# Edge attention in units of consecutive edges, edge and fix phases as one loop, dense phases in pairs

## What was changed

A unit of the edge work is now 1000 consecutive edges: partition p of unit u holds edges 1000u + 8p to 1000u + 8p + 7. The index loads are laid out for that, with the neighbours of every partition of every unit, and flags for whole partitions pass through DRAM once (`runs`). The carry is worked out in every unit: the last sums of the partitions are transposed, scanned with the carry of the unit before as the start, and transposed back. With that the fix work follows the edge work of its unit in one loop, one to three units behind, and sums and targets stay in SBUF instead of passing through DRAM. In layers 0 and 2 GpSimd normalizes the edge rows and scatters in the same loop; the centring of these rows goes from GpSimd to VectorE. In the dense phases of layers 0 and 1 two units become one pair of 2048 nodes with 16 consecutive rows per partition: loads, stores and the first layer norm are of the pair, and the centring matmul of both halves is four 64x64 matmuls. The order of work in the loops on ScalarE and VectorE, and the PSUM banks, are set anew for this; the dense phase of layer 2 stays. The core of the diff:

```diff
+PAIRS = UNITS // 2
+PAIR_TAIL = (N - (PAIRS - 1) * 2 * ROWS) // (2 * GP)
...
-PHASES = [(kind, layer) for layer in range(3) for kind in ("dense", "edge", "fix")]
-RAW = [(k, l) for k, l in PHASES if l != 1 and k != "fix"]
+PHASES = [(kind, layer) for layer in range(3) for kind in ("dense", "edge")]
+RAW = [(k, l) for k, l in PHASES if l != 1]
+PAIRED = [("dense", 0), ("dense", 1)]
+AHEAD = 4
...
-        targets = [dram(f"targets{l}", [EUNITS, 128, GP, D]) for l in range(3)]
-        sums = [dram(f"sums{l}", [EUNITS, 128, PW, GP]) for l in range(3)]
+        runs = dram("runs", [1, EUNITS * 128])
...
+            def by_unit(t):
+                return t.rearrange("(u p g) -> p u g", p=EP, g=GP)
+            def columns(t):
+                return t.rearrange("p (u g) -> p u g", g=GP)
+            sp.dma_start(columns(src_i[0:EP, :]), by_unit(src)).then_inc(e_loaded, 16)
+            sp.dma_start(columns(dst_i[0:EP, :]), by_unit(dst)).then_inc(e_loaded, 16)
+            sp.dma_start(prev_i[1:EP, :], by_unit(dst)[0:EP - 1, :, GP - 1]).then_inc(e_loaded, 16)
+            sp.dma_start(prev_i[0:1, 1:EUNITS], by_unit(dst)[EP - 1:EP, 0:EUNITS - 1, GP - 1]).then_inc(e_loaded, 16)
+            sp.dma_start(next_i[0:EP - 1, :], by_unit(dst)[1:EP, :, 0]).then_inc(e_loaded, 16)
+            sp.dma_start(next_i[EP - 1:EP, 0:EUNITS - 1], by_unit(dst)[0:1, 1:EUNITS, 0]).then_inc(e_loaded, 16)
...
+            def scatter(ph, u):
+                w(pool, last(ph).done(ph, u))
+                for g in range(GP):
+                    k = u.n * GP + g
+                    pool.indirect_dma_start(out=result[ph[1]][:, :],
+                                            out_offset=bass.IndirectOffsetOnAxis(ap=sidx[:, k:k + 1], axis=0),
+                                            in_=leaving(ph)[:, u.slot, g, :], in_offset=None,
+                                            bounds_check=N - 1, oob_is_err=False).then_inc(scattered.sems[u.slot], 16)
...
+                    for u in at(-3):
+                        scatter(ph, u)
...
             def whole_sums(ph, u):
                 h, hh = u.slot, HEADS[ph[1]]
-                dve.tensor_copy(CB[:, h, :], head[:, bass.ds(u.n * GP, GP)]).then_inc(heads_copied.sem, 1)
-                w(dve, heads_copied.done(ph, u))
-                w(dve, sums_loaded.done(ph, u))
-                for g in range(GP):
-                    ins = dve.scalar_tensor_tensor(out=T[:, h, 0:D + hh, g], in0=carry[:, 0:D + hh], scalar=CB[:, h, g:g + 1],
-                                                   in1=SIN[:, h, 0:D + hh, g], op0=ALU.mult, op1=ALU.add)
-                ins.then_inc(whole_sums_ready.sem, 1)
+                w(dve, carry_turned.done(ph, u))
+                dve.tensor_tensor(out=CS[:, 0:D + hh, :],
+                                  in0=psA[:, 0:D + hh].unsqueeze(2).to_broadcast([128, D + hh, GP]),
+                                  in1=head[:, u.n * GP:u.n * GP + GP].unsqueeze(1).to_broadcast([128, D + hh, GP]),
+                                  op=ALU.mult).then_inc(carry_spread.sem, 1)
+                w(dve, carry_spread.done(ph, u))
+                dve.tensor_tensor(out=T[:, h, 0:D + hh, :], in0=CS[:, 0:D + hh, :], in1=S[:, h, 0:D + hh, :],
+                                  op=ALU.add).then_inc(whole_sums_ready.sem, 1)
...
-                def go_on(u):
+                def sums_of(u):
                     h = u.slot
                     w(dve, messages_ready.done(ph, u))
                     w(dve, flags_spread.done(ph, u))
-                    dve.scalar_tensor_tensor(out=PAY[:, h, 0:D + hh, 0], in0=S[:, 1 - h, 0:D + hh, GP - 1], scalar=CB[:, h, 0:1],
-                                             in1=PAY[:, h, 0:D + hh, 0], op0=ALU.mult, op1=ALU.add
-                                                 ).then_inc(carried_on.sem, 1)
-                def sums_of(u):
-                    h = u.slot
-                    w(dve, carried_on.done(ph, u))
-                    w(dve, sums_stored.before(ph, u))
                     flat_ = [b[:, h, 0:D + hh, :].rearrange("p c g -> p (c g)") for b in (S, FL, PAY)]
                     dve.tensor_tensor_scan(out=flat_[0], data0=flat_[1], data1=flat_[2], initial=0.0,
                                            op0=ALU.mult, op1=ALU.add).then_inc(sums_ready.sem, 1)
+                def carry_of(u):
+                    w(dve, last_sums_turned.done(ph, u))
+                    if u.n:
+                        w(dve, carry_scanned.done(ph, Unit(u.n - 1)))
+                    at = u.n * EP
+                    first_ = carryT[0:D + hh, at:at + 1] if u.n else 0.0
+                    dve.tensor_tensor_scan(out=carryT[0:D + hh, at + 1:at + EP + 1],
+                                           data0=throughT[0:D + hh, u.n * 128:u.n * 128 + EP], data1=psA[0:D + hh, 0:EP],
+                                           initial=first_, op0=ALU.mult, op1=ALU.add).then_inc(carry_scanned.sem, 1)
                 def body(at):
+                    if ph in FFN:
+                        for u in at(-3):
+                            squares2(ph, u)
                     for u in at(-1):
-                        clip(u)
+                        whole_sums(ph, u)
+                        attention(ph, u)
+                    for u in at(-2):
+                        norm1(ph, u)
+                    if ph in FFN:
+                        for u in at(-3):
+                            norm2(ph, u)
+                    if ph in BACK:
+                        for u in at(-3):
+                            residual(ph, u)
+                    for u in at(0):
+                        products(u)
                     if ph in RAW:
                         for u in at(3):
                             sum_x(ph, u)
-                    for u in at(-1):
+                            centre_x(ph, u)
+                    for u in at(0):
+                        clip(u)
                         message(u)
+                        sums_of(u)
                     if ph in RAW:
-                        for u in at(2):
+                        for u in at(3):
                             squares0(ph, u)
                     for u in at(0):
-                        products(u)
-                    for u in at(-1):
-                        go_on(u)
-                        sums_of(u)
+                        carry_of(u)
                 return body
...
+            def pair_in(ph, m, s):
+                if s == 0:
+                    w(pe, (x_normed if ph in RAW else rows_loaded).done(ph, m))
+                else:
+                    w(pe, turned_rows_kept.done(ph, half(m, 0)))
+                for j in range(4):
+                    g = 2 * j + s
+                    ins = pe.transpose(psT[1][:, 128 * j:128 * j + 128],
+                                       N0[:, m.slot, 2 * g:2 * g + 2, :].rearrange("p a d -> p (a d)"), ident[:, :])
+                ins.then_inc(rows_turned.sem, 1)
+            def pair_centred(ph, m):
+                w(pe, turned_rows_kept.done(ph, half(m, 1)))
+                for s in range(2):
+                    for r in range(2):
+                        p, c = slice(64 * r, 64 * r + 64), slice(64 * s, 64 * s + 64)
+                        ins = pe.matmul(psC[r][c, :], (center_in if ph[1] == 1 else center)[p, p],
+                                        HT[p, m.slot, s, :, :].rearrange("p j n -> p (j n)"), start=True, stop=True)
+                ins.then_inc(centred_ready.sem, 1)
...
+                def pairs_(at):
+                    for m in at(0):
+                        hidden(ph, half(m, 1))
+                    for m in at(1):
+                        pair_centred(ph, m)
+                    for m in at(0):
+                        to_rows(ph, half(m, 0))
+                    for m in at(2):
+                        pair_in(ph, m, 0)
+                    for m in at(1):
+                        variance(ph, half(m, 0))
+                    for m in at(0):
+                        net_out(ph, half(m, 1))
+                    for m in at(1):
+                        variance(ph, half(m, 1))
+                        hidden(ph, half(m, 0))
+                    for m in at(0):
+                        to_rows(ph, half(m, 1))
+                    for m in at(2):
+                        pair_in(ph, m, 1)
+                    for m in at(1):
+                        net_out(ph, half(m, 0))
...
+                def last_sums(u):
+                    w(pe, sums_ready.done(ph, u))
+                    if u.n:
+                        w(pe, variance_logged.done(ph, Unit(u.n - 1)))
+                    pe.transpose(psA[0:D + hh, 0:128], S[:, u.slot, 0:D + hh, GP - 1], ident[:, :]
+                        ).then_inc(last_sums_turned.sem, 1)
+                def carry(u):
+                    w(pe, carry_scanned.done(ph, u))
+                    pe.transpose(psA[:, 0:D + hh], carryT[0:D + hh, u.n * EP:u.n * EP + 128], ident[0:D + hh, 0:D + hh]
```

(152 more changed lines are left out.)

480 lines of the change are left out of this document (212 added, 268 removed).

## The program it belongs to

```python
Qh, Kh, Vh, Eh = h @ wq, h @ wk, h @ wv, edge_attr @ we
s = sum(Kh[src] * Qh[dst] * Eh, -1) / sqrt(DH)
score = exp(clip(s, -5, 5))
wV = segment_sum(Vh[src] * score, dst); Z = segment_sum(score, dst)
h1 = layer_norm(h + (wV / (Z + 1e-6)) @ wo + bo)
out = layer_norm(h1 + relu(h1 @ w1 + b1) @ w2 + b2)
```

## Where the time went without the edit

| what | us |
|---|---|
| median of 3 runs | 3239.14 (3237.21 to 3243.93) |
| profiled execution, its time and its span | 3242.97, 3241.1 |
| layer 0: first row load of the edge phase; first whole sums of the fix phase | 658; 868 |
| layer 1: first row load of the dense, of the edge phase; first whole sums | 1169; 1767; 1928 |
| layer 2: first row load of the dense, of the edge phase; first whole sums | 2244; 2791; 2946 |
| busy, TensorE / VectorE / ScalarE / GpSimd | 2531 / 2333 / 2006 / 2024 |

### Profiler output for the unedited kernel

One profiled execution on the slowest core, in us unless ns is written; L12 is line 12 of the kernel. 1 busy time (PEld: TensorE's weight loads), 2 busy tenths in 40 slices (PEclk: granted clock), 3 DMA queues, 4 the chain that ended last, 5 costly groups with the idle time before them and its releaser, 6 DMA issues.

```text
span 3241.1 us, 34298 instructions
## 1 busy us (share of the span) xinstructions
PE 2530.7 (78%) x9768; PEld 1159.6 (36%) x9768; DVE 2332.6 (72%) x4033; ACT 2006.2 (62%) x3995; POOL 2023.8 (62%) x2069
## 2 busy tenths in 40 slices
PE   5999999968788759999998988772777770396563
PEld 2333333346433223333333753331333330263321
DVE  6888888779866427777776778763999990497552
ACT  3888888855454437887786545442888880373331
POOL 6777774045277767777760005776777567794776
PEclk9999999989898869999998989885999995698786
DMA  2444444255322125666663543221777773463321
GB/s 71 139 137 137 136 137 123 84 160 172 123 80 69 46 80 184 188 181 184 188 184 125 181 142 112 91 77 60 227 226 227 225 215 89 117 199 121 98 94 43
DMA packets 249717, 443.45 MB, mean 137 GB/s; under 512 B 53221, under 2 KB 59711, under 8 KB 249529
## 3 DMA queue, kind: packets, MB, share of 16 engines
q1 hardware_dynamic: 191512, 384.36, 35.8%
q0 software_dynamic: 58016, 56.92, 8.8%
HBM read 274.00 MB, written 169.78 MB: 137 GB/s over the span
## 4 chain that ended last, share of the span: by engine, by line
PE 44%; DVE 18%; issue 17%; POOL 16%; DMA 2%; ACT 1%; SPq 1%; POOLq 1%; DVEq 0%; ACTq 0%
PE banks L1301 7%; PE banks L1309 7%; PE banks L1315 7%; PE banks L1324 6%; PE banks L1320 5%; PE banks L1277 5%; POOL x L631 5%; POOL out_dram L631 4%; POOL normed L631 4%; DVE st L994 3%; POOL GB L620 3%; PE banks L1332 3%; DVE st L1009 2%; DVE N L1018 2%; DVE NT L1037 2%
## 5 line engine op out<-in xcount | busy, mean ns | idle before, releaser
L1277 PE MATMUL banks<-ident,N 128*128 128x128 f32 x2076 | 319.9, 284 | 330.7 <-POOL N L651 144.5
L620 POOL DMA_INDIRECT GB<-x,gidx x400 | 381.4, 953 | 169.5 <-issue 118.5
L620 POOL DMA_INDIRECT GB<-normed,gidx x400 | 402.5, 1006 | 131.0 <-issue 121.8
L1277 PEld LDWEIGHTS banks<-ident,N 128*128 128x128 f32 x2076 | 244.3, 144 | 635.4 <-issue 376.3
L620 POOL DMA_INDIRECT GB<-in_x_dram,gidx x400 | 388.1, 970 | 132.3 <-issue 132.3
L712 ACT ACTIVATE SQ<-banks,vec 128x512 f32<-128x512 f32 x369 | 251.9, 683 | 332.3 <-PE banks L1304 215.2
L1309 PE MATMUL banks<-SQ,mean 128*128 128x512 f32 x738 | 423.8, 657 | 10.7 <-ACT SQ L712 10.7
L1301 PE MATMUL banks<-HT,center 128*128 128x512 f32 x492 | 293.8, 681 | 140.8 <-DVE HT L1026 134.2
L1058 DVE TENSOR_TENSOR N<-banks,st 128x512 f32<-128x512 f32 x246 | 169.7, 690 | 275.0 <-ACT st L708 203.4
L724 ACT ACTIVATE HID<-banks,vec 128x512 f32<-128x512 f32 x492 | 309.4, 679 | 56.4 <-PE banks L1315 56.4
L994 DVE TENSOR_REDUCE st<-X 128x8 f32<-128x512 f32 (+1 forms) x246 | 192.8, 784 | 150.2 <-DMA X<-ends 120.2
(11 more groups left out here) (157 smaller groups left out, 4753.0 us busy)
## 6 DMA issues: line engine op xcount, KB each, us to landing
X<-in_x_dram SPq DMA_DIRECT2D x194, 256.0 KB, 2.7
X<-x SPq DMA_DIRECT2D x194, 256.0 KB, 2.7
ends<-GB SPq DMA_DIRECT2D x75, 512.0 KB, 4.1
X<-ends SPq DMA_DIRECT2D x50, 512.0 KB, 4.1
normed<-N SPq DMA_DIRECT2D x97, 256.0 KB, 2.0
N<-normed SPq DMA_DIRECT2D x97, 256.0 KB
x<-OUT SPq DMA_DIRECT2D x97, 256.0 KB, 2.2
out_dram<-OUT SPq DMA_DIRECT2D x97, 256.0 KB, 3.2
```

What stands on the lines that cost most here:

```text
L620: pool.indirect_dma_start(out=GB[:, slot, g, :], out_offset=None, in_=table[l][:, :], in_offset=bass.IndirectOffsetOnAxis(ap=gidx[:, u, g: ...
L1277: ins = pe.transpose(to[:, 128 * j:128 * j + 128], rows[:, h, g0 + 2 * j:g0 + 2 * j + 2, :].rearrange("p g d -> p (g d)"), ident[:, :])
```

## Timing with the edit

The kernel now needs 7.3% less time.

The changed kernel takes 3004.14 us, the median of four runs (3003.28 to 3007.01); the kernel before, beside it, 3241.53 us. The ratio is 0.9268 (95% interval 0.925 to 0.9286): 7.3% faster. The profiled execution has a span of 3005.2 us, against 3241.1.

A forecast was written before the change was run, and what follows sets the result against it. The prediction took TensorE to bound the dense stages of layers 0 and 1 and a cross-engine chain through the carry the fused units: 3239 - 164 (fusing) - 90 (pairs) + 10 (index loads) = 2995 us, given as 2990, 2890 to 3100.

The forecast's parts named there:

- The fused stages: Edge and fix phases in one loop: units of 16.5, 15 and 14 us, 1273 us in all, saving 164 us.
- the carry's chain: Fused loops: scores, clip, weights, message, sums, transpose, scan and transpose back set 16.5 us per unit, no 13, in layer 0.
- The dense pairs: Dense stages of layers 0 and 1: overlapping 64x64 centring matmuls save some 45 us per stage, 90 us in all.
- Layer 2's dense stage: The dense stage of the last layer, claimed to stay unchanged, so no gain or loss was counted.
- The index loads: Ahead of the first stage: loads become thousands of small pieces and add 10 us.
- the sum of 2995 us: Whole kernel: 3239 - 164 - 90 + 10 us, predicted as 2990 us, 2890 to 3100.

## Review

### Why the prediction was right, and where its steps failed

**The main cause.** The kernel is faster because edge and fix work, which ran one after the other with another engine full in each, now run beside each other. Before, a unit of layer 0 took 7.6 us in the edge phase, and VectorE was busy for 138.44 of 140 us. The carry step in the chain of waits before, and the window:

```profile
725.16 1.77 DVE PAY L1194
...
732.73 1.77 DVE PAY L1194
```

```profile
700.00:840.00 140.00, 123.12 (x640) 83.92 (x637) 138.44 (x149) 82.26 (x186) 77.10 (x74) 0.93 0.54 171
```

Then it took 10.5 us in the fix phase, where GpSimd issued eight scatters of 1.31 us and the others mostly waited. Fused, a unit takes 15.28 us in place of 18. The three pairs of phases took 1438 us and the three fused stages, with everything changed but the dense pairs, 1288: 150 us of the 236 by which the span fell. That kernel took 3084.36 us, against 3241.32 before and 3004.14 with the pairs. It is not that VectorE has less to do: its busy time over these stages is 930 us before and 944 after. Nor is it the saved DRAM traffic: with the stores and loads of sums and targets put back beside the fused loops the kernel took 3007.19 us, and in the edge phase before, shown above, VectorE was full while the DMA share was 0.54.

**The fused stages: size nearly right, reason wrong.** The prediction forecast 164 us, from units of 16.5, 15 and 14 us with 45 us of filling and draining each; 150 us came. Measured are 15.28, 15.8 and about 13.7 us; 25 units of layer 0 are 382 of its 454 us, so filling and draining cost 72 us there. So in layer 0 a unit shorter than forecast and a longer filling and draining cancelled, by luck. The step that failed was the reason for these lengths, that the carry's chain over scores, weights, sums and two transposes would set them. In layer 0 a unit is as long as a ring of waits, a round through the engines that closes on itself once per unit, and this ring runs past the carry: a kernel without the carry whose TensorE is filled with repeated matmuls has the same 15.28 us per unit and 3003.94 us in all. VectorE, 91% busy, is not the limit: with 0.47 us less work per unit in that kernel it only waited longer for ScalarE. What sets the length is a ring of ScalarE, VectorE and TensorE work, with two branches of 15.28 and 15.24 us, since with one link of 0.94 us moved out of the first the kernel still took 3005.43 us; shortening both was not tried. In layer 1, at 71% VectorE and 86% TensorE, no engine is full, and its chain runs past the carry too. In layer 2 the carry lies in the chain, but in the same kernel without it that stage takes 395 us in place of 399; GpSimd's eight scatters and its normalization, which the prediction had at 12.4 us, take 13.1 of the 13.7 us.

**The dense pairs: right in mechanism and nearly in size.** Forecast were 45 us per stage, from quadrants (64x64 corners of TensorE's array) that overlap; measured 61 and 36 us in the dense stages, less 10 us each in the edge stage behind. Without the pairs the kernel took 3084.36 us, 80 us more. In layer 0 TensorE's chain takes 11.0 us per pair, where two single units took 12.3. Group of the centring matmuls after, from 100 to 580 us:

```profile
L1356 PE MATMUL banks<-HT,center 64*64 64x512 f32 x352 | 47.9, 615 | 0.0
```

Those are eight per pair, 0.615 us each, in 47.9 / 44 = 1.09 us for a pair, so they overlap some fourfold. Full-size matmuls before took 87.8 us for 78 units, 2.25 us for two. The page "TensorEngine Tiling (Array Packing)" of the Trainium skill, section Tiling Modes, lists 64x64 as four independent tiles; the trace agrees. That the stage behind starts later goes with a first load of 12 and 14 us in place of 4 and 6; what delays these loads was not tried.

**Layer 2's dense stage, forecast unchanged: wrong.** It fell from 547 to 505 us. The change moves the steps at which gathered rows are stored in this stage too, and the prediction read over that. The stage ends with its gathers, and GpSimd had waited 41.7 us for buffers whose store came too late in the program. With the old steps put back alone the kernel took 3047.81 us, 44 us more, and the stage 546 us.

**The index loads, forecast at 10 us: too small.** The first centring matmul of dense 0 starts at 83.08 us, before at 44.76: 38 us later; without the pairs that stage ended 32 us later. The chain of waits of the changed kernel, at its start:

```profile
3.90 3.97 SPq L407
7.91 4.35 SPq L408
12.30 5.70 SPq L409
18.55 4.87 SPq L411
...
44.23 18.05 DMA runs<-through
...
62.67 17.26 DMA X<-in_x_dram
```

Of the six index loads, four are of some 3100 small pieces. Four of the six issues hold the queue for 4 to 6 us each, two of them for loads of only 24 pieces (L409, L411) that are issued behind one of thousands; before, no index load held it for more than 0.4 us. More than that is the round trip of the flags, which the prediction left out: their store in pieces of 4 bytes lasts 18 us, the queue waits for it although the flags are needed only in the first fused stage, and the next rows then land beside an 850 KB broadcast 17 us later. That the round trip costs what the chain shows was not tested by a run of its own.

So the sum of 2995 us, given as 2990, came out near because errors cancelled. By the spans 41 us were gained in layer 2 that it did not see, against 22 us more than forecast at the start, 14 us less from the fused stages and 12 us less from the pairs.

### What to carry to other kernels

Two phases that fill different engines are worth fusing even when the fused loop fills none. For its length, count the longest round of waits through the in-order engines (layers 0 and 1 here) as well as the busiest engine with the gaps between its instructions (GpSimd in layer 2), and look for parallel branches of the same length before shortening one. Where a stage ends with a queue of gathers, the step at which their buffers are freed can set its end. And read what stands ahead of the first load: small pieces there are paid before any engine has work.

### What the runs showed of the hardware that was not expected

Less work on TensorE made the kernel slower. Without the carry's two short matmuls TensorE waited 1.43 us in one piece per unit in layer 0; right behind it the centring matmul took 2.01 us in place of 1.05, which is the lower of the clock's two levels, 1.2 GHz in place of 2.4, and the granted clock from 700 to 1000 us was 0.91 in place of 1.00. The kernel took 3040 us; with matmuls repeated into that gap the clock was 1.00 there and the time 3004 us. The page "TensorE: Matmul & The Clock Gate" of the Trainium skill, section "What's actually happening", says that activity of the engine is what releases the throttle; these two runs agree.

The running-sum scan on VectorE takes 1291 ns in layer 1 and 2576 ns in layer 0, where GpSimd's 1.9 us elementwise normalization runs beside it. The "GPSIMD Engine Reference" of the Trainium skill, section Specifications, says that GpSimd shares its SBUF interfaces with VectorE and contends with instructions that have two SBUF inputs, as this scan has; the trace agrees. It cost nothing that shows in layer 0, where the scan lies beside the ring. In layer 2 it takes 2633 ns and lies in the chain of waits; what it costs there was not tried.
